# The last head group's output codes as full weights, and x loaded two tiles at a time, in an attention and feed-forward layer

**Profile.** The page is one execution under the profiler, slowest core; times in us unless marked ns, Lnnn a source line. Parts: engine busy times, 40 slices in busy tenths (PEclk is TensorE's granted clock), DMA queues, the critical chain, the costliest instruction groups (busy, mean ns, idle before and its releaser), DMA issues.

```text
span 185.1 us, 3458 instructions; the slowest of 8 cores (182.1 to 185.1 us)
## 1 busy us (share of the span) xinstructions
PE 155.0 (84%) x1090; PEld 108.8 (59%) x1090; DVE 155.2 (84%) x417; ACT 134.9 (73%) x260; POOL 98.8 (53%) x83
## 2 busy tenths in 40 slices
...
GB/s 133 270 320 349 312 331 352 115 281 30 0 290 53 3 281 289 113 308 304 356 60 312 145 21 361 104 312 296 347 168 347 335 216 2 0 0 0 4 0 57
DMA packets 6066, 35.06 MB, mean 189 GB/s; under 512 B 672, under 2 KB 928, under 8 KB 2976
## 3 DMA queue, kind: packets, MB, share of 16 engines
...
HBM read 34.57 MB, written 0.26 MB: 188 GB/s over the span
## 4 chain that ended last, share of the span: by engine, by line
PE 38%; POOL 32%; issue 12%; DVE 8%; ACT 5%; DMA 3%; SPq 0%; POOLq 0%; ACTq 0%; DVEq 0%
POOL swapped L438 9%; POOL roped L443 6%; PE bank L1005 5%; POOL codes L417 5%; PE bank L1007 5%; PE bank L1006 5%; POOL roped L432 4%; POOL acc L424 4%; POOL probs L468 4%; PE bank L961 4%; PE bank L910 4%; PE bank L920 4%; PE bank L906 3%; DMA up<-x 3%; DVE yt L741 3%
## 5 line engine op out<-in xcount | busy, mean ns | idle before, releaser
L741 DVE SCALAR_TENSOR_TENSOR yt<-bank,scales_sb,yt 128x128 f32<-128x128 f32 x128 | 35.4, 342 | 1.9 <-PE bank L981 1.6
L920 PE MATMUL bank<-roped 128*128 128x128 f32 (+3 forms) x64 | 24.1, 466 | 3.0 <-DVE lowest L721 2.2
L711 DVE SCALAR_TENSOR_TENSOR acc<-bank,scales_sb,acc 128x512 f32<-128x512 f32 x32 | 23.9, 748 | 3.0 <-PE bank L910 1.4
L910 PE MATMUL bank<-xt_hi,codes 128*128 128x512 f16 x60 | 23.5, 392 | 1.5 <-DVE pair L696 0.7
L468 POOL TENSOR_SCALAR probs<-probs,recips 128x128 f32<-128x128 f32 (+3 forms) x32 | 17.8, 563 | 12.6 <-DVE recips L728 12.3
L417 POOL TENSOR_SCALAR codes<-codes_in 128x2048 f16<-128x2048 int32 (+1 forms) x15 | 22.5, 1502 | 3.3 <-DMA codes_in<-qkv_codes 2.2
L910 PE MATMUL bank<-xt_lo,codes 128*128 128x512 f16 x60 | 23.2, 387 | 0.0
L615 ACT ACTIVATE probs<-probs,lowest 128x128 f32<-128x128 f32 (+3 forms) x32 | 17.8, 557 | 5.5 <-DVE lowest L721 5.3
L906 PE MATMUL bank<-xt_hi,codes 128*128 128x128 f16 x128 | 18.1, 225 | 4.3 <-ACT part L597 2.7
L438 POOL TENSOR_TENSOR swapped<-swapped,rope_sb 128x1024 f32<-128x1024 f32 x8 | 18.9, 2365 | 5.3 <-ACT swapped L609 5.3
L961 PE MATMUL bank<-pt,v_sb 128*128 128x128 f32 (+3 forms) x70 | 19.2, 417 | 0.1
(11 more groups left out here) (109 smaller groups left out, 384.1 us busy)
## 6 DMA issues: line engine op xcount, KB each, us to landing
...
```

What stands on the lines that cost most here:

```text
L711: last = nc.vector.scalar_tensor_tensor(out=dst, in0=src[:], scalar=by, in1=so_far, op0=ALU.mult, op1=ALU.add)
L741: nc.vector.scalar_tensor_tensor(out=yt[:, nb], in0=out_bank(nn)[:, nb * OWN:(nb + 1) * OWN], scalar=o_sc[:, nb, nn:nn + 1], in1=yt[:, nb] ...
L910: last = nc.tensor.matmul(dst[:], wk[:, kb], xx[:, kb], start=xx is xt_hi, stop=xx is xt_lo)
L920: nc.tensor.matmul(s_bank[nn % 2][:, 0:seen(n)], roped[:, g % 2, Q, n * P:(n + 1) * P], roped[:, g % 2, K, 0:seen(n)], start=True, stop=Tr ...
```

**Starting point.**

| | us |
|---|---|
| median of 3 runs | 188.05 (186.49 to 200.92) |
| the profiled execution's own time | 186.92 |
| its span, first to last instruction, slowest core | 185.1 |

**Reference program.**

```
# x: (2, 512, 512) f32; 32 query heads, 8 K/V heads of 128; codes 0..15, a scale per 128 rows and column
w(codes, scales) = (codes - 8) * repeat(scales, 128, axis=0)
n = layernorm(x)
q, k, v = n @ w(q), n @ w(k), n @ w(v)        # rotary positions on q and k, causal softmax
x = x + softmax(q k^T / sqrt(128) + mask) v @ w(o)
n = layernorm(x); n = n * rsqrt(mean(n^2) + 1e-5) * ln_w
x = x + (silu(n @ gate^T) * (n @ up^T)) @ down^T     # 1792 hidden columns, f32
```

**Change tried.** For the last of the eight groups, GpSimd multiplies the converted codes by scales that the host has spread over 128 partitions (a load of 1 MB more, into the place of the position table), and writes f32 weights. TensorE multiplies them by the f32 values of the four heads, which accumulate in PSUM, one bank for each block of the output; VectorE adds four blocks in place of sixteen, and the last group has no low part. x lies by partition in DRAM and is loaded as two transfers of two tiles. The lists of steps of all five engines are written anew.

```diff
-    x_dram = dram("x", [TT, P, HID])
+    x_dram = dram("x", [P, TT, HID])
+    wide_dram = dram("o_scales_wide", [P, O_COLS])
...
+        o_weights = sb("o_weights", [P, HPG, HID])
+        o_wide = rope[:].rearrange("p a b s -> p (a b s)")
+        o_last = roped[:, 0, 0]
...
         def out_bank(nn):
-            if nn == NH - 1:
-                return s_bank[0]
-            return bank[7] if nn < NH - LATE else (*pj_bank, bank[7])[(nn - NH + LATE) % LATE_BANKS]
+            if nn >= EXACT:
+                return (s_bank[0], *pt_bank, pj_bank[0])[nn - EXACT]
+            return bank[7] if nn < EXACT - LATE else (*pj_bank, bank[7])[(nn - EXACT + LATE) % LATE_BANKS]
...
                 if name == "load_x":
-                    sp.dma_start(x_in_sb[:, int(at)], x_dram[int(at)]).then_inc(x_in[int(at)], 16)
+
+                    two = slice(int(at), int(at) + 2)
+                    sp.dma_start(x_in_sb[:, two], x_dram[:, two]).then_inc(x_in[int(at) // 2], 16)
...
+                if name == "load_wide":
+
+                    for g in (NKV - 2, NKV - 1):
+                        done(sp, cos_set, g)
+                        done(sp, sin_set, g)
+                    sp.dma_start(o_wide, wide_dram).then_inc(wide_in, 16)
...
+                if name == "widen":
+
+                    pool.wait_ge(swap_done, NKV)
+                    done(pool, cos_set, NKV - 2)
+                    done(pool, cos_set, NKV - 1)
+                    done(pool, code_conv["O"], NKV - 1)
+                    pool.wait_ge(wide_in, 16)
+                    nc.gpsimd.tensor_tensor(o_weights[:].rearrange("p h c -> p (h c)"),
+                                            o_codes[:, (NKV - 1) % 2].rearrange("p h c -> p (h c)"), o_wide,
+                                            ALU.mult).then_inc(weights_set, 1)
...
+            def add_last(nb):
+                dve.wait_ge(out_done, EXACT + nb + 1)
+                dve.wait_ge(y_added, NB * (EXACT - 1) + nb + 1)
+                nc.vector.tensor_tensor(yt[:, nb], out_bank(EXACT + nb)[:, 0:OWN], yt[:, nb],
+                                        ALU.add).then_inc(y_added, 1)
...
+            def out_last(nb):
+                if nb == 0:
+                    pe.wait_ge(weights_set, 1)
+                    pe.wait_ge(o_hi_set, NKV + 1)
+                    pe.wait_ge(s_masked, TT * NKV)
+                    pe.wait_ge(pt_copied, turn_of(NKV - 1, TT - 1) + 1)
+                if nb == NB - 1:
+
+                    last = max(nn for nn in range(EXACT) if out_bank(nn) is pj_bank[0])
+                    pe.wait_ge(y_added, NB * (last + 1))
+                for h in range(HPG):
+                    o_head = o_last.rearrange("p (t h c) -> p t h c", h=HPG, c=OWN_T)[:, :, h]
+                    last = nc.tensor.matmul(out_bank(EXACT + nb)[:, 0:OWN],
+                                            o_weights[:, h, nb * P:(nb + 1) * P], o_head, start=h == 0,
+                                            stop=h == HPG - 1)
+                last.then_inc(out_done, 1)
```

The end of the lists for VectorE and GpSimd, and the start of VectorE's, with the loads' list of after:

```diff
 VectorE, start
-look.0 look.1 moment.0 moment.1 variance.0 inverse.0 look.2 norm_x.0 look.3 moment.2 variance.1 variance.2
+look.0 moment.0 variance.0 look.1 inverse.0 moment.1 norm_x.0 variance.1 look.2 inverse.1 moment.2 norm_x.1 look.3
 VectorE, end
-add_out.2@5 recip.1@7 paired.V3@7 recip.2@7 add_out.3@5 out_lo.1@6 masked.3@7 add_out.0@6 recip.3@7 add_out.1@6
-add_out.2@6 out_lo.0@7 out_lo.1@7 add_out.3@6 add_out.0@7 add_out.1@7 add_out.2@7 add_out.3@7 split_lo.0 center.0
+recip.1@7 add_out.2@5 recip.2@7 masked.3@7 split_lo.0 recip.3@7 out_lo.1@6 add_out.3@5 add_out.0@6 add_out.1@6
+add_out.2@6 split_lo.1 add_out.3@6 add_out.0@7 add_out.1@7 add_out.2@7 add_out.3@7 center.0 center.1 z_lo.0
 GpSimd, end
-normed.3@6 normed.0@7 normed.1@7 normed.2@7 set_mean normed.3@7
+normed.3@6 normed.0@7 normed.1@7 normed.2@7 normed.3@7 widen set_mean
 loads, end
-load.Q@7 load.Q@6 load.O@3 load.O@4 load.KV@7 load_up.3 load.O@5 load_up.0 load.O@6 load_up.1 load.O@7 load_gate.2
-load_up.2 load_gate.0 load_gate.1 load_down load_gate.3 store
+load_up.2 load_up.1 load.O@3 load_gate.2 load.KV@7 load.Q@7 load_gate.1 load.O@4
+load.O@5 load_gate.0 load_gate.3 load_up.3 load.O@6 load.O@7 load_wide load_down
+store
```

More of the change, by code:

```diff
@@ L60 @@
 PRODUCT_BANK = [i % (8 if i < FIRST_PRODUCTS else PJ_BANKS) for i in range(len(PRODUCTS))]
+EXACT = NH - HPG
 LATE, LATE_BANKS = 6, 3
@@ L79 @@
[L79 to L83, removed]
@@ L91 @@
[L91 to L95, removed]
@@ L96 @@
[L96 to L104, removed]
-DVE_STEPS = """
-look.0 look.1 moment.0 moment.1 variance.0 inverse.0 look.2 norm_x.0 look.3 moment.2 variance.1 variance.2
-inverse.1 xt_lo.0 scale.Q moment.3 variance.3 norm_x.1 inverse.2 inverse.3 norm_x.3 scale.V xt_lo.1 xt_lo.2
-scale.K xt_lo.3 paired.K1@0 paired.K2@0 paired.K3@0 paired.Q1@0 paired.Q3@0 add_pairs@0 paired.V1@0 paired.V2@0
@@ L109 @@
[L109 to L123, removed]
@@ L124 @@
-add_out.2@5 recip.1@7 paired.V3@7 recip.2@7 add_out.3@5 out_lo.1@6 masked.3@7 add_out.0@6 recip.3@7 add_out.1@6
-add_out.2@6 out_lo.0@7 out_lo.1@7 add_out.3@6 add_out.0@7 add_out.1@7 add_out.2@7 add_out.3@7 split_lo.0 center.0
[L126 to L129, removed]
+load_x.0 load_x.2 load_scales load.KV@0 load.Q@0 load.Q@1 load.KV@1 load_rope
@@ new lines @@
+load_mask load.KV@2 load.KV@3 load.Q@2 load.Q@3 load.KV@4 load.O@0 load_up.0
+load.Q@5 load_own load.Q@4 load.O@1 load.KV@6 load.KV@5 load.O@2 load.Q@6
+load_up.2 load_up.1 load.O@3 load_gate.2 load.KV@7 load.Q@7 load_gate.1 load.O@4
+load.O@5 load_gate.0 load_gate.3 load_up.3 load.O@6 load.O@7 load_wide load_down
+store"""
+POOL_STEPS = """
+norm_x.2 convert.Q@0 set_mask convert.Q@1 convert.KV@1 sine@0 convert.KV@2 add_pairs@1 convert.Q@2 normed.0@0
+sine@1 normed.1@0 normed.2@0 convert.Q@3 normed.3@0 convert.KV@3 normed.0@1 add_pairs@2 normed.1@1 cosine@2
@@ new lines @@
+convert.KV@4 sine@2 normed.2@1 rope_sum@2 convert.Q@4 normed.3@1 add_pairs@3 convert.Q@5 cosine@3 normed.1@2
+normed.0@2 sine@3 normed.2@2 rope_sum@3 add_pairs@4 convert.KV@5 normed.3@2 cosine@4 normed.0@3 sine@4 normed.1@3
+rope_sum@4 normed.2@3 normed.3@3 convert.Q@6 add_pairs@5 convert.KV@6 normed.0@4 cosine@5 sine@5 rope_sum@5
+normed.1@4 convert.KV@7 normed.2@4 convert.Q@7 normed.3@4 add_pairs@6 cosine@6 sine@6 normed.0@5 normed.1@5
+rope_sum@6 normed.2@5 normed.3@5 normed.0@6 add_pairs@7 cosine@7 normed.1@6 sine@7 normed.2@6 rope_sum@7
@@ new lines @@
+normed.3@6 normed.0@7 normed.1@7 normed.2@7 normed.3@7 widen set_mean"""
+ACT_STEPS = """
+root.0 root.1 xt_hi.0 root.2 root.3 xt_hi.1 convert.KV@0 xt_hi.2 xt_hi.3 table.Exp scaled.K0@0 scaled.Q0@0
+scaled.Q2@0 scaled.V0@0 swap@0 scaled.K0@1 scaled.Q0@1 copy_v@0 scaled.Q2@1 scaled.V0@1 exp.0@0 exp.1@0 swap@1
+scaled.K0@2 exp.2@0 copy_pt.0@0 scaled.Q0@2 exp.3@0 scaled.Q2@2 copy_pt.1@0 copy_pt.2@0 exp.0@1 exp.1@1
+scaled.V0@2 copy_pt.3@0 convert.O@0 scaled.K0@3 swap@2 out_hi.1@0 exp.2@1 copy_v@1 scaled.Q0@3 copy_pt.0@1
@@ new lines @@
+scaled.Q2@3 copy_pt.1@1 copy_pt.2@1 scaled.V0@3 exp.3@1 convert.O@1 exp.0@2 copy_pt.3@1 scaled.K0@4 swap@3 exp.1@2
+exp.2@2 out_hi.1@1 scaled.Q0@4 copy_v@2 copy_pt.0@2 scaled.Q2@4 copy_pt.1@2 copy_pt.2@2 scaled.V0@4 exp.3@2 swap@4
+exp.0@3 scaled.K0@5 exp.1@3 copy_pt.3@2 convert.O@2 exp.2@3 scaled.Q0@5 exp.3@3 copy_v@3 scaled.Q2@5 copy_pt.0@3
+out_hi.1@2 copy_pt.1@3 copy_pt.2@3 scaled.V0@5 copy_pt.3@3 exp.0@4 swap@5 exp.1@4 convert.O@3 scaled.K0@6 copy_v@4
+exp.2@4 out_hi.1@3 copy_pt.0@4 scaled.Q0@6 copy_pt.1@4 exp.3@4 scaled.Q2@6 copy_pt.2@4 exp.0@5 scaled.V0@6
@@ new lines @@
+copy_pt.3@4 exp.1@5 swap@6 convert.O@4 scaled.K0@7 copy_v@5 exp.2@5 copy_pt.0@5 exp.3@5 out_hi.1@4 scaled.Q0@7
+copy_pt.1@5 exp.0@6 scaled.Q2@7 copy_pt.2@5 copy_pt.3@5 convert.O@5 exp.1@6 swap@7 scaled.V0@7 exp.2@6 exp.3@6
+copy_v@6 out_hi.1@5 copy_pt.0@6 copy_pt.1@6 convert.O@6 copy_pt.2@6 split_hi.0 exp.0@7 exp.1@7 copy_pt.3@6 exp.2@7
+convert.O@7 exp.3@7 out_hi.1@6 copy_v@7 copy_pt.0@7 copy_pt.1@7 copy_pt.2@7 split_hi.1 copy_pt.3@7 out_hi.0@7
+out_hi.1@7 table.Sqrt split_hi.2 z_hi.0 z_hi.1 y.keep z_hi.2 z_hi.3 split_hi.3 y.root split_hi.4 table.Silu silu.0
@@ new lines @@
+split_hi.5 h_hi.0 silu.1 split_hi.6 split_hi.7 split_hi.8 silu.2 h_hi.1 split_hi.9 silu.3 h_hi.2 split_hi.10
+h_hi.3 split_hi.11"""
+DVE_STEPS = """
+look.0 moment.0 variance.0 look.1 inverse.0 moment.1 norm_x.0 variance.1 look.2 inverse.1 moment.2 norm_x.1 look.3
+moment.3 variance.2 inverse.2 variance.3 xt_lo.0 inverse.3 norm_x.3 scale.V scale.K xt_lo.1 xt_lo.2 scale.Q
+xt_lo.3 paired.K1@0 paired.K2@0 paired.K3@0 paired.Q1@0 paired.Q3@0 add_pairs@0 paired.V1@0 paired.V2@0 cosine@0
+paired.V3@0 paired.K1@1 paired.K2@1 paired.K3@1 paired.Q1@1 rope_sum@0 paired.Q3@1 masked.0@0 masked.1@0
@@ new lines @@
+paired.V1@1 recip.0@0 paired.V2@1 paired.V3@1 masked.2@0 cosine@1 paired.K1@2 recip.1@0 paired.K2@2 masked.3@0
+recip.2@0 paired.K3@2 rope_sum@1 paired.Q1@2 masked.0@1 masked.1@1 recip.3@0 paired.Q3@2 recip.0@1 paired.V1@2
```

(81 more changed lines are left out.)

16 lines of the change are left out of this document (4 added, 12 removed).

**Predicted.** The path after the last softmax was taken to run through VectorE, with attention full on three engines. From the profiled 186.9 us, 2.5, 0.5 and 0.7 were subtracted, giving 183.2 us, in 180.3 to 186.6 us 8 times in 10.

**Outcome.** Faster: a run takes 1.2% less time than it did.

The kernel takes 185.12 us (median of 20 runs, 183.01 to 187.57) against 186.67 us before (median of 20, 185.55 to 200.92). The ratio to the kernel before is 0.988, 95% interval 0.9847 to 0.9912: faster, by about 2.2 us, but by less than 2%. Ratios with an interval compare the undisturbed executions alone, medians take in all of them, so the two can differ (the medians alone give 0.992).

A forecast was written before the change was run, and what follows sets the result against it.

The forecast's parts named there:

- the outcome given the best chance, over 2% faster: Whole kernel: more than 2% faster, chance 0.48, against 0.45 for within 2% and 0.07 for slower by over 2%.
- The end: After the last softmax, up to the centring of y: 1.3 to 3.3 us gained, taken as 2.5 us.
- GpSimd's product: Last head group: GpSimd's added product over 2048 columns takes about 4.7 us, since 1024 took 2.36 us.
- the float32 products: Last head group's output on TensorE: multiplying float32 weights over 2048 columns takes 4.7 us at most.
- the weight split that stood ahead of the centring: VectorE before centring y: the 2.2 us split moves ahead, into time where VectorE waits for the last scores.
- The rival of wide scales that land late: GpSimd's last product: scales landing at 145 us start it 9 us later, kernel about 193 us; slower by over 2%: 0.07.
- The feed-forward: After the mean: shorter TensorE idling improves the granted clock from 0.86, giving back about 0.5 us; the rest only moves forward.
- The attention stage: Attention, full on three engines, changes only in order: 0 us, give or take 1.5 us.
- The start: Start of the kernel: norm_x.0 no longer stands behind the third tile of x, but Q codes are needed too; 0.7 us gained.

**Why the prediction was right in its direction and range, and where it missed.**

The forecast was 183.2 us, 3.7 less than the profiled execution before, in a range of 180.3 to 186.6. Measured were 185.12 us, a ratio of 0.988 (0.9847 to 0.9912). The direction is right and the time lies in the range, but 3.7 us were forecast and about 2.2 (by the ratio) or 1.6 (by the medians) came, and the outcome given the best chance, over 2% faster, did not come. That the sum was no further off is in part luck: the start went the wrong way, and the attention stage and the feed-forward gave more than was put down for them. The mean core of the two profiled executions gained 2.2 us up to the centring, 1.2 in the attention stage and 1.2 in the feed-forward, and lost 0.8 at the start.

**The main cause of the measured outcome** is two effects of opposite sign. The gain is at the end of attention, where VectorE was the fullest engine (busy 17.9 us of a stretch of 20.18). Dequantising the last head group takes twelve additions of about 0.26 us and a low part of 0.84 us from it, 4 us together. That shortens the stretch to the centring of y from 20.18 to about 18.0 us on all eight cores and leaves room for a second weight split of 2.3 us ahead of the centring, by which the feed-forward is shorter. With x loaded as before, the changed kernel took 182.36 us against 186.42 beside it; with the last group put back as well, in an order that suits it, and the second split behind the centring again, 186.48 against 187.31. Read on core 1, whose clock held in both, 2.0 us of the difference lie ahead of the centring and 1.7 behind it (0.8 of these because the second run's order is worse there than the old one, 35.65 against 34.84 us). The new order of steps gave the rest: 1.4 us in the attention stage, and 1.8 at the start where x was loaded as before. Loading x in two transfers of two tiles gives part of the gain back: 185.12 against 182.36 us, and alone in the kernel before it cost 3.6 us by the ratio (1.0194, 1.0139 to 1.0249; the medians are 191.21 and 186.42).

**The end: 2.5 us were forecast up to the centring of y.** The stretch from the last position sum to the first centring fell from 20.18 to 18.01 us on core 1, by 2.2. Near, and its parts held: GpSimd's product was put at 4.7 us and took 4.12; the float32 products at 4.7 at most and took 3.78; the weights were ready before TensorE wanted them (142.94 against 143.68 us on core 6). One reason given carried little: the weight split that stood ahead of the centring was counted as a gain by its move into time where VectorE waits. VectorE waited for 2.3 us of this stretch before. With the split moved and the sixteen additions kept it waited for 1.7 us and the stretch was 19.97 us, 0.2 less than before. What freed it was the work left out. The rival of wide scales that land late, priced at about 193 us (183.2 and 9 more are 192), did not come: they had landed at 132.4 us, 6 us ahead of their use. The Trainium skill ("GPSIMD Engine Reference", section 3.1) gives a GpSimd tensor_tensor of 2048 float32 elements about 4.5 us; the trace has 4.12 for this one with a bf16 input.

**The feed-forward: 0.5 us from a shorter wait and a better clock.** It gained 0.9 us on core 1 (34.84 to 33.94 from the centring to the last step), whose clock in this stage was full in both kernels, and 1.75 on core 6. So there are two parts. The first is the second weight split ahead of the centring: with only the first one ahead the stretch was 35.65 us, and with both ahead but the last group as before it was 33.9 to 34.0, as in the changed kernel. The second is the clock: the three cores of the kernel before whose clock was low until 151 to 153 us took 35.70 to 35.75 us, the four on which it never fell or was full again by 145.2 us took 34.79 to 34.85; in the kernel after none fell there and all eight took 33.94 to 34.05. The term was mis-sized: the core that it was read from, core 0, gained 1.75 us (35.74 to 33.99), about half of it by the clock.

**The attention stage: 0, give or take 1.5.** It went from 99.06 to 99.51 us on six cores, and 100.6 to 100.7 on two, to 97.69 to 98.49 on seven; core 6, whose clock fell twice, lost 0.8. The clock is not the reason for the 1.4 us: cores 1, 3, 5 and 7 of the kernel before had some 7 us at half clock here and core 4 half of that, and all took 99.06 to 99.09; after, cores 1 and 3 with a spell of 3.4 us and cores 5 and 7 with none all took 97.69 to 97.71. Within the bounds, and the reordering gave more than nothing.

**The start: 0.7 us gained. This is the step that failed.** It was read from the list of steps, in which the first normalisation no longer stands behind the arrival of the third tile of x, and took the transfers of x for as fast as before. Tile by tile, x's first statistics began at 3.48 to 4.09 us on the eight cores; in pairs at 4.69 to 7.79. The first sine product, which was at 25.17 and 25.07 us on cores 1 and 6, moved to 24.30 and 29.06. So on one core 0.9 us were gained, near the forecast, and on another 4.0 lost, and the metric takes the other; in the mean of eight cores 0.8 were lost. With x by tile and the same new lists it came at 22.98 to 24.02 us on all eight cores, 1.8 us earlier in the mean than before: the gain of the list was real, and larger than forecast, and the load in pairs hid it. The Trainium skill's rule in "DMA: Bandwidth & Descriptors", section "Bandwidth", is to batch transfers to 1 MiB or more for at least 75% of peak. For a load that work waits for, these runs decide the other way: 256 KB four times, tile after tile in DRAM, was 2.8 us better than 512 KB twice. With four transfers and the new order in DRAM kept the kernel took 184.59 us against 187.31 beside it (ratio 0.9835, 0.9784 to 0.9886), between the two, so how much of this is the size of a transfer and how much the order in DRAM is not shown.

**What made a late x cost more than it was late.** On core 6 the last of x's statistics ended 3.2 us later than before, and small VectorE steps then ran into GpSimd's code conversions. Two of them, and the conversions beside them, in the timelines of core 6 of the kernel after, and one of another kind on core 4:

```profile
14.33 1.76 DVE L833 TENSOR_SCALAR o_up<-v_top 128x8 f32<-128x8 f32 x1
...
17.45 1.87 DVE L863 TENSOR_SCALAR scales_sb<-scales_sb 128x128 f32<-128x128 f32 x1
...
14.16 1.90 POOL L422 TENSOR_SCALAR codes<-codes_in 128x2048 f16<-128x2048 int32 x1 [0.92 <-DMA codes_in<-qkv_codes]
...
17.35 1.90 POOL L422 TENSOR_SCALAR codes<-codes_in 128x2048 f16<-128x2048 int32 x1 [0.81 <-DMA codes_in<-qkv_codes]
...
14.37 1.75 DVE L829 SCALAR_TENSOR_TENSOR v_top<-v_power 128x8 f32<-128x8 f32 x1
```

The same two steps on core 6 of the run with x by tile:

```profile
11.50 0.12 DVE L831 TENSOR_SCALAR o_up<-v_top 128x8 f32<-128x8 f32 x1
...
13.01 0.21 DVE L861 TENSOR_SCALAR scales_sb<-scales_sb 128x128 f32<-128x128 f32 x1
...
13.90 1.90 POOL L422 TENSOR_SCALAR codes<-codes_in 128x2048 f16<-128x2048 int32 x1 [3.49 <-DMA codes_in<-qkv_codes]
```

Steps of 0.12 and 0.21 us took 1.76 and 1.87 us, and each ended within 0.1 us of the conversion that it had met. That is 3.3 us in the chain that leads to the first projections. Seven of the eight cores had a small step stretched to between 0.77 and 1.88 us in the kernel after, cores 4 and 6 two of them, and these two were the last to reach the first sine product (29.11 and 29.06 us; the others 24.12 to 26.09). None had one with x by tile, where these steps were over before the codes came, at 13.69 us at the earliest. The kernel before had a mild form: one step of 0.41 to 0.93 us on seven cores. The Trainium skill ("SBUF — State Buffer", section "Who interferes with whom") has a lock: a VectorE tensor_scalar in a mode that uses both port pairs blocks fully until a GpSimd instruction that started first has ended. The trace agrees for the two steps of core 6 (0.12 and 0.21 us became 1.76 and 1.87); that they ran in such a mode isn't shown. That the lateness and these blocks together are the 2.8 us is read from the traces; no run took the blocks alone away.

**The spread of the cores.** The forecast reasoned on one core. With x in four transfers, the 41 core spans with a mean clock of 0.99 or more average 176.3 us, and those at 0.981 or less 180.2; in the one run of eight in which no core fell below 0.998 the time was 178.96 us, in the others 182.03 to 183.49. So a core whose mean clock is low takes about 4 us more of the changed kernel. In the traces these are cores whose clock fell twice early in attention (25 to 43 us by tile; 31 to 48 on core 6 of the kernel after), with an attention stage of 101.3 to 101.5 us; a single spell of 3.4 us near 25 to 30 us, on cores 0 to 3 of the kernel after, left it at 97.70 to 98.49, against 97.69 to 98.22 without one. The average core span went from 183.5 to 177.7 us with x by tile, 5.8 less, and the time from 186.42 to 182.36, 4.1 less. Part of the 5.8 is that many cores no longer fell: the 88 core spans of the kernel before beside it all had a mean clock of 0.99 or less, and 36 of the 64 with x by tile had 0.997 or more. What decides which core drops stays open: two cores with nearly the same TensorE work in the 4 us before (1.83 and 2.01 us busy) went opposite ways.
